# Softmax sums from matmuls against a block of ones, and staged rows of x, in a five-stage decoder kernel

## The chip, the core and the metric

One Trainium2 chip, one of its cores. The metric is the device time of one execution in microseconds (us). The kernel runs as one program with five stages, one after the other.

## What is computed

The program is two decoder layers over x of 2048 rows by 512: self-attention, cross-attention and a ternary FFN, then latent attention, axial cross-attention and a quantised FFN, each followed by a residual sum and a layer norm. The rows are taken as B = 8 sequences of S = 256 positions. The change touches the transposed reading of x in stages 2 to 4 and the attention of stage 4, of which this is the reference:

```python
q = (x @ Wq).reshape(b, n, N_HEADS, HEAD_DIM)          # 32 heads of 16
k, v = jnp.split(ctx @ Wkv, 2, axis=-1)
...
q = apply_axial_rope(q, pos_map)
k = apply_axial_rope(k, ctx_pos_map)
logits = jnp.einsum('bqhd,bkhd->bhqk', q, k) * scale
w = jax.nn.softmax(logits, axis=-1)
attn = jnp.einsum('bhqk,bkhd->bqhd', w, v)
return attn.reshape(b, n, N_HEADS * HEAD_DIM) @ Wout + bout
```

## The kernel before

Each engine has its own instruction stream, and streams meet at semaphores. `x` stays in SBUF over all stages. A stage opens its own tiles, and all engines meet at its end. Stages are: `opening_stage`, `ternary_ffn_stage` (stage 2, tiles s2), `latent_attention_stage` (stage 3), `axial_attention_stage` (stage 4, about 1982 to 2566 us) and `quantised_ffn_stage`.

In stages 2, 3 and 4 TensorE transposes the rows of the next sequence straight out of `core.x`, 2 blocks of 128 rows (`x_over`, `rows_over` with of = "x"), and ScalarE copies the transposes out of PSUM.

Stage 4 goes over the 8 sequences in `steps_of(b)`, each 32 steps n, one for each head, in which every engine issues its work in an order written out by hand. At step n TensorE issues, in this order: `greatest` (scores of head n, queries in rows, only for the row maximum, into one of two banks `a_ps`), `rows_over` (transposes into `t_ps`), `scores` (of head n - 11, keys in rows, with the maximum already subtracted through extra columns), `outputs` where n is a multiple of 4, and `project` (the projections of queries, keys, values and outputs, over one bank `f_ps`, at the steps Q_AT = 10, 14; K_AT = 19, 21; V_AT = 12, 13; Y_AT = 16, 18). Before it may write the maximum scores of head n, VectorE must have reduced those of head n - 2. ScalarE takes the exponentials (L1838) and the transposes out of `t_ps`. GpSimd splits rotated queries and keys into high and low parts (`split`), group by group, when all rotations of the next sequence are done.

A group is 8 heads; g = 0 to 3. `outputs(b, m)` is one "quad": four heads of group g = m // 2 with parity e = m % 2, whose results go to partitions 0, 32, 64 and 96 of `o_ps`, columns e * 256 onward. The stationary matrix is `v` of 32 columns, 16 values and 16 ones, so rows 16 to 31 of each strip are the softmax sums:

```python
mm = pe.matmul(o_ps[32 * pair:32 * pair + 32, e, :], v[:, k, GH * g + 2 * pair + e, :],
               pT[:, 4 * e + pair, k, :], start=(k == 0), stop=(k == QT - 1))
```

VectorE takes a group's result over in four instructions. At step 21 + 8g (OUT_LAG, modulo 32) `turned_outputs` (L1953) transposes `o_ps` in blocks of 32 by 32 into SBUF, so that positions lie in partitions, and frees `o_ps` (`o_out`). One step later come `sums_of_outputs` (L1959: reciprocal of 16 columns, ahead of that step's maximum), `scaled_outputs` (L1964: product, right after the maximum) and `outputs_back` (L1970: transpose into `oT`, at the end of the step). The first quad of a group waits for `o_out`, the output projection for `oT_full`. `values` (L1923) copies projected values into `v`. `rotate` (L1908 to L1915) rotates queries and keys. The layer norm of the previous sequence stands at the steps 24, 26 and 28 (LN_AT), its small steps on 128x2 at L52 to L56.

## Time and profile before

| | |
|---|---|
| Time, median of 3 runs | 2795.32 us (2794.37 to 2799.2) |
| Time of the profiled execution | 2795.32 us |
| Its span | 2793.5 us |
| Instructions | 40584 |
| Mean granted TensorE clock | 0.962 |
| Busy, TensorE / VectorE / ScalarE / GpSimd | 87% / 62% / 44% / 10% |

Busy is the share of the span in which an engine works on at least one instruction. A matmul on 32-bit floats shows as two records. The idle time before a group of instructions is given with what ended it.

### The profile page before, as it was taken

The numbers are of one execution on the slowest core, as the hardware profiler recorded it, in microseconds if no ns is written. First come the engines' busy times: TensorE is split into PE (matmuls) and PEld (weight loads), VectorE is DVE, ScalarE is ACT, GpSimd is POOL, SyncE is SP. The second block draws the span as 40 slices with busy tenths as digits, with TensorE's granted clock in tenths as the row PEclk, the third lists the DMA queues.
The fourth block names the chain that finished last, engine by engine and source line by source line (L and its number), as shares of the span: only waits on it lengthen the run. The fifth ranks groups of instructions, "written<-read, shape, count | busy, mean of one in ns | idle before, by whom it ended". The sixth has DMA issues, their size and how long they took to land. (4 is left out here: it accounts for less than half of the span.)

```text
span 2793.5 us, 40584 instructions
## 1 busy us (share of the span) xinstructions
PE 2419.5 (87%) x14706; PEld 1886.5 (68%) x14722; DVE 1732.2 (62%) x5047; ACT 1233.2 (44%) x2998; POOL 292.4 (10%) x773
## 2 busy tenths in 40 slices
PE   5879999999992899989999999999598888886597
PEld 3668999999882899757766766676365555553354
DVE  6655767667786566544554454455366666666797
ACT  2434544545444121143543453444265555554675
POOL 3221000000000000000000000000121111110244
PEclk8999999999996999999999999999799999998799
DMA  4101211211103200000000000000100000001200
GB/s 162 61 23 38 73 35 35 79 36 58 53 9 122 106 1 1 2 1 1 1 1 1 1 1 1 1 1 1 53 5 5 5 5 5 5 5 56 88 27 31
DMA packets 41445, 83.29 MB, mean 30 GB/s; under 512 B 4768, under 2 KB 18080, under 8 KB 40096
## 3 DMA queue, kind: packets, MB, share of 16 engines
q1 hardware_dynamic: 41248, 80.70, 8.2%
q8 instruction: 119, 1.95, 0.3%
q14 instruction: 78, 0.64, 0.1%
HBM read 72.30 MB, written 8.39 MB: 29 GB/s over the span
## 5 line engine op out<-in xcount | busy, mean ns | idle before, releaser
L1941 DVE TENSOR_REDUCE s_nmax<-s_a_ps 128x2 f32<-128x512 f32 x256 | 172.3, 683 | 170.2 <-PE s_a_ps L1733 166.5
L651 ACT ACTIVATE s_p<-s_ms,s_nmax 128x256 f32<-128x256 f32 x256 | 128.5, 503 | 192.3 <-DVE s_nmax L754 192.3
L754 DVE CUSTOM_DVE_ANT_0 s_ms<-s_s_ps,s_bias 128x256 f32<-128x256 f32 x256 | 98.2, 422 | 176.2 <-PE s_s_ps L529 175.7
L1351 ACT ACTIVATE l_wo_w<-l_wo_w,s_nmax 128x128 f32<-128x128 f32 (+1 forms) x256 | 114.4, 447 | 197.7 <-DVE s_nmax L1446 196.9
L512 PE MATMUL s_q_ps<-s_xT,s_wh 128*128 128x256 f32 x1024 | 190.0, 286 | 0.0
L1194 PE MATMUL s_s_ps<-l_wqb_w,s_lT 128*128 128x512 f32 x384 | 175.7, 597 | 16.0 <-DVE l_wo_w L1416 15.3
L904 PE MATMUL s_h_ps<-s_xh,s_t 128*128 128x256 f32 x704 | 173.6, 285 | 8.7 <-DVE s_xl L989 8.7
L1838 ACT ACTIVATE s_pT<-s_s_ps 128x512 f32<-128x512 f32 x256 | 151.8, 607 | 49.4 <-PE s_s_ps L1746 47.1
L562 PE MATMUL s_y_ps<-s_wh,s_oT 128*128 128x512 f32 x512 | 173.5, 400 | 0.0
L904 PE MATMUL s_h_ps<-s_xl,s_t 128*128 128x256 f32 x704 | 173.1, 284 | 0.0
L1733 PE MATMUL s_a_ps<-s_kTz,s_qTx 128*128 128x256 f32 x512 | 138.6, 354 | 39.1 <-DVE s_nmax L1941 37.9
L512 PEld LDWEIGHTS s_q_ps<-s_xT,s_wh 128*128 128x128 f32 x1024 | 165.8, 194 | 6.0 <-issue 0.5
L1446 DVE CUSTOM_DVE_ANT_0 l_wo_w<-s_s_ps,s_bias 128x128 f32<-128x128 f32 (+1 forms) x256 | 81.0, 354 | 117.8 <-PE s_s_ps L1235 115.2
L1733 PEld LDWEIGHTS s_a_ps<-s_kTz,s_qTx 128*128 128x128 f32 x512 | 84.6, 195 | 95.6 <-DVE s_nmax L1941 49.8
L512 PE MATMUL s_q_ps<-s_xT,s_wl 128*128 128x256 f32 x512 | 146.0, 285 | 0.0
L904 PEld LDWEIGHTS s_h_ps<-s_xh,s_t 128*128 128x128 f32 x704 | 135.4, 192 | 14.1 <-DVE s_xl L989 9.2
L904 PEld LDWEIGHTS s_h_ps<-s_xl,s_t 128*128 128x128 f32 x704 | 135.5, 192 | 2.6
L952 ACT ACTIVATE s_u<-s_h_ps,s_scale 128x256 f32<-128x256 f32 x88 | 41.9, 477 | 207.5 <-PE s_h_ps L904 207.5
L1194 PEld LDWEIGHTS s_s_ps<-l_wqb_w,s_lT 128*128 128x128 f32 x384 | 71.0, 190 | 89.5 <-issue 65.1
L646 ACT CAST s_qT<-s_q_ps 128x512 fp32r<-128x512 f32 x64 | 37.7, 589 | 208.9 <-PE s_q_ps L512 208.9
L529 PE MATMUL s_s_ps<-s_kT,s_qT 128*128 128x256 f32 x768 | 116.6, 288 | 13.7 <-DVE s_qT L759 13.2
L1431 DVE COPY l_wo_w<-s_s_ps 128x128 f32<-128x128 f32 x64 | 18.7, 292 | 176.1 <-PE s_s_ps L1194 175.6
(297 smaller groups left out, 6497.6 us busy)
## 6 DMA issues: line engine op xcount, KB each, us to landing
s_x_raw<-kept SPq DMA_DIRECT2D x24, 512.0 KB, 3.3
s_c_in<-in_ctx_T SPq DMA_DIRECT2D x32, 256.0 KB, 2.7
l_wqb_w<-in_l_xwq SPq DMA_DIRECT2D x4, 1024.0 KB, 7.5
l_wqb_w<-in_l_xwo SPq DMA_DIRECT2D x4, 1024.0 KB, 10.3
kept<-s_x_raw SPq DMA_DIRECT2D x8, 512.0 KB, 2.7
l_wo_w<-in_l_wo SPq DMA_DIRECT2D x1, 4096.0 KB, 15.0
s_raw<-in_l_w1T SPq DMA_DIRECT2D x2, 2048.0 KB, 10.4
s_raw<-in_l_w2T SPq DMA_DIRECT2D x2, 2048.0 KB, 22.1
```

The lines of the kernel that those rows point to most:

```text
L512: mm = pe.matmul(q_ps[:, j % 2 * S:(j % 2 + 1) * S], weight(of, "q", k, slice(j * HD, (j + 1) * HD)), xT[:, u % 2, by, k, :], start=(k == ...
L529: mm = pe.matmul(s_ps[:, h % 2, q * S:(q + 1) * S], qT[:, of, h % 4, q * P:(q + 1) * P], kT[:, u % 2, by, h % PER // 2, :], start=(n == 0) ...
L562: mm = pe.matmul(y_ps[:, q, :], oT[:, of, h % 4, q * P:(q + 1) * P], weight(by, "o", j, slice(0, D)), start=(j == 0 and n == 0), stop=(j = ...
L651: act.activation(p[:, h % PR, q, :], ms[:, h % 2, q, :], ACT.Exp, scale=-1.0, bias=nmax[:, h % PR, q:q + 1], accum_out=den[:, h % PR, q:q ...
L754: dve.tensor_tensor_reduce(ms[:, h % 2, q, :], s_ps[:, h % 2, q * S:(q + 1) * S], bias[:, h // PER % B, :], -SCALE, 3.0e38, ALU.add, ALU.m ...
L904: mm = pe.matmul(h_ps[:, f % 2, n * S:(n + 1) * S], t[:, k, f * P:(f + 1) * P], xp[:, k, :], start=(k == 0 and xp is xh), stop=(k == DK - ...
L1194: mm = pe.matmul(t, lT[:, k, q * P:(q + 1) * P], wqb_sb[:, k, chunk * 512:(chunk + 1) * 512], start=(k == 0), stop=(k == QL - 1))
L1351: act.activation(p[:, h % PR, q, 0:(q + 1) * P], ms[:, h % 2, q, 0:(q + 1) * P], ACT.Exp, scale=-1.0, bias=nmax[:, h % PR, q:q + 1], accum ...
L1446: last = dve.tensor_tensor_reduce(ms[:, h % 2, q, 0:n], s_ps[:, at[1], q * S:q * S + n], bias[:, S - n:S], -SCALE, 3.0e38, ALU.add, ALU.mi ...
L1733: mm = pe.matmul(a_ps[:, n % 2, q * S:(q + 1) * S], qTx[:, g % 2, pair, q * P:(q + 1) * P], kTz[:, GH * g + 2 * pair + e, :], start=True, ...
L1838: act.activation(pT[:, j % GH, :, :], s_ps[:, j % 2, :].rearrange("p (k n) -> p k n", k=QT), ACT.Exp).then_inc(s_out, 1)
L1941: dve.tensor_reduce(nmax[:, g % 2, :, 2 * pair + e], a_ps[:, n % 2, :].rearrange("p (q k) -> p q k", q=QT), AX_X, ALU.max, negate=True).th ...
```

## The change

In stages 2, 3 and 4 GpSimd first copies the rows of a sequence into a tile `xs` of fixed place, and TensorE transposes from there. The copy for sequence b waits until ScalarE has emptied the transposes of sequence b - 1 (`xs_free`), and TensorE waits for the copy (`xs_full`). In stage 4, `rows_of(b + 1)` stands behind the split of group 1.

In stage 4 `v` holds, for an even head, 16 values and 16 zeros, for an odd head 16 zeros and 16 values. A new tile `one` holds ones in the same halves. Both heads of a pair are summed in PSUM into one strip: values into `o_ps[.., 0, :]`, softmax sums into `o_ps[.., 1, :]`. Each quad now issues 16 matmuls. VectorE takes a reciprocal of the 256 columns of sums out of PSUM (step 21 + 8g, after that step's maximum) and, one step later and at the end of the step, multiplies them with the values into `oT`. The two transposes are gone, and `o_out`, now given by the product, frees `o_ps` and releases the output projection too.

Stages 2 and 3 get the same edits; those of stage 2 are shown, with all of stage 4:

```diff
@@ -875,6 +877,14 @@
             for weight in ahead_behind:
                 weight.load(sp)
+        @block.gpsimd
+        def _(pool):
+            for b in range(0, B):
+
+                pool.wait_ge(xs_free, b + 1)
+                core.apart(pool)
+                pool.tensor_copy(xs[:, :, :], core.x[:, bass.ds(b * QT, QT), :]).then_inc(xs_full, 1)
+
         @block.tensor
         def _(pe):
             for n in range(3):
@@ -883,12 +893,12 @@
                 pe.matmul(m_ps[:, n:n + 1], core.ones[:, :], mag[:, n:n + 1], start=True, stop=True).then_inc(mag_full, 1)
                 pe.wait_ge(scaled, n + 1)
             def x_over(b):
+                pe.wait_ge(xs_full, b + 1)
                 for q in range(QT):
                     pe.wait_ge(a_out, b * QT + q + 1)
                     for k in range(DK):
-                        mm = pe.transpose(a_ps[:, q, k * P:(k + 1) * P], core.x[:, b * QT + q, k * P:(k + 1) * P],
-                                          core.ident[:, :])
+                        mm = pe.transpose(a_ps[:, q, k * P:(k + 1) * P], xs[:, q, k * P:(k + 1) * P], core.ident[:, :])
                     mm.then_inc(a_full, 1)
             def round_of(b, more):
@@ -943,6 +954,8 @@
                     act.wait_ge(a_full, b * QT + q + 1)
                     act.copy(xh[:, :, q * P:(q + 1) * P],
                              a_ps[:, q, :].rearrange("p (k n) -> p k n", k=DK)).then_inc(a_hi, 1)
+
+                act.sem_inc(xs_free, 1)
             def round_of(b, more):
                 for f in range(FT):
@@ -1574,11 +1600,10 @@
         qTm = m.sb("qTm", [P, 2, PAIRS, S], F32R)
         kTz = m.sb("kTz", [P, H, S], F32R)
         v = m.sb("v", [P, QT, H, 2 * HD])
+        one = m.sb("one", [P, 2, 2 * HD])
         nmax = m.sb("nmax", [P, 2, QT, GH])
         pT = m.sb("pT", [P, GH, QT, S])
-        turned = m.sb("turned", [P, 2, S // 32, 2 * HD])
-        rden = m.sb("rden", [P, 2, S // 32])
-        scaled = m.sb("scaled", [P, S // 32, 2, HD])
+        rden = m.sb("rden", [P, S])
         oT = m.sb("oT", [P, G, S])
         r = m.sb("r", [P, QT, D])
         w = m.norm_tiles()
@@ -1631,9 +1656,19 @@
         @block.gpsimd
         def _(pool):
+            def rows_of(b):
+
+                pool.wait_ge(xs_free, b + 1)
+                core.apart(pool)
+                pool.tensor_copy(xs[:, :, :], core.x[:, bass.ds(b * QT, QT), :]).then_inc(xs_full, 1)
+
             pool.memset(blank[:, :], 0.0).then_inc(fixed, 1)
+            rows_of(0)
             pool.tensor_copy(identr[:, :], core.ident[:, :])
-            pool.memset(v[:, :, :, :], 1.0)
+            pool.memset(v[:, :, :, :], 0.0)
+            for e in range(2):
+                for part in range(2):
+                    pool.memset(one[:, e, part * HD:(part + 1) * HD], 1.0 if e == part else 0.0)
             pool.wait_ge(fixed, 1)
             n = G * QT * GH
             for rows in (qx, kx):
@@ -1669,6 +1704,8 @@
                             cp = pool.tensor_tensor(low, rot[:, which, q, heads, :], to[:, :, 0, :].bitcast(F32),
                                                     ALU.subtract)
                     cp.then_inc(x_full, 1)
+                    if g == 1 and has(b, "next"):
+                        rows_of(b + 1)
                 step.end()
             split(0)
@@ -1680,17 +1717,19 @@
         def _(pe):
             def rows_over(b, at, bank, of, g, q):
-                if of == "m":
+                if of == "x":
+                    pe.wait_ge(xs_full, b + 1)
+                elif of == "m":
                     pe.wait_ge(max_full, b * G + g + 1)
-                elif of != "x":
+                else:
                     pe.wait_ge(x_full, b * G + g + 1)
                 pe.wait_ge(t_out, at + 1)
                 for k in range(4):
                     to = t_ps[:, bank, k * P:(k + 1) * P]
                     if of == "x":
-                        mm = pe.transpose(to, core.x[:, b * QT + q, k * P:(k + 1) * P], core.ident[:, :])
+                        mm = pe.transpose(to, xs[:, q, k * P:(k + 1) * P], core.ident[:, :])
                     else:
                         rows = (kx if of == "k" else qx)[:, g, q, 2 * k:2 * k + 2, :]
                         mm = pe.transpose(to.bitcast(F32R), rows, identr[:, :])
@@ -1705,7 +1744,7 @@
                     pe.wait_ge(c_full, b * 16 + 16)
                 if of == "y" and q == 0:
-                    pe.wait_ge(oT_full, b * G + G)
+                    pe.wait_ge(o_out, b * G + 1 + G)
                 over, weights, blocks = {"q": (xT, wq_sb, DK), "k": (cT, wk_sb, CK), "v": (cT, wv_sb, CK),
                                          "y": (oT, wo_sb, G)}[of]
@@ -1757,9 +1796,14 @@
                     pe.wait_ge(o_out, b * G + g + 1)
                 for k in range(QT):
-                    for pair in range(PAIRS):
-                        mm = pe.matmul(o_ps[32 * pair:32 * pair + 32, e, :], v[:, k, GH * g + 2 * pair + e, :],
-                                       pT[:, 4 * e + pair, k, :], start=(k == 0), stop=(k == QT - 1))
+                    for part in range(2):
+                        for pair in range(PAIRS):
+                            ones_or_values = one[:, e, :] if part else v[:, k, GH * g + 2 * pair + e, :]
+
+
+                            mm = pe.matmul(o_ps[32 * pair:32 * pair + 32, part, :], ones_or_values,
+                                           pT[:, 4 * e + pair, k, :], start=(e == 0 and k == 0 and part == 0),
+                                           stop=(e == 1 and k == QT - 1 and part == 1))
                 mm.then_inc(pv_done, 1)
             def steps_of(b):
@@ -1818,6 +1863,9 @@
                 cols = slice(q * P, (q + 1) * P)
                 if of == "x":
                     act.copy(xT[:, :, cols], t).then_inc(t_out, 1)
+                    if q == QT - 1:
+
+                        act.sem_inc(xs_free, 1)
                 elif of == "k":
                     heads = slice(GH * g, GH * (g + 1), 2)
@@ -1920,7 +1968,8 @@
                     dve.wait_ge(pv_done, b * QUADS + 2)
                 t = f_ps[:, :].rearrange("p (h d) -> p h d", h=H)
-                dve.tensor_copy(v[:, q, :, 0:HD], t).then_inc(f_out, 1)
+                dve.tensor_copy(v[:, q, 0::2, 0:HD], t[:, 0::2, :])
+                dve.tensor_copy(v[:, q, 1::2, HD:2 * HD], t[:, 1::2, :]).then_inc(f_out, 1)
                 if q == QT - 1:
                     dve.sem_inc(c_free, 1)
@@ -1947,40 +1996,20 @@
                     dve.wait_ge(high_in, b * G + g + 1)
                     dve.tensor_tensor(low, nmax[:, g % 2, :, :], high.bitcast(F32), ALU.subtract).then_inc(max_full, 1)
-            def turned_outputs(b, g):
+            def sums_of_outputs(b, g):
+
                 dve.wait_ge(pv_done, b * QUADS + 2 + 2 * g + 2)
-                dve.transpose(turned[:, :, :, :].rearrange("p e j c -> p (e j c)"),
-                              o_ps[:, :, :].rearrange("p e s -> p (e s)")).then_inc(o_out, 1)
-
-            def sums_of_outputs(b, g):
-
-                dve.wait_ge(o_out, b * G + g + 2)
-                dve.reciprocal(rden[:, :, :], turned[:, :, :, HD]).then_inc(rden_in, 1)
+                dve.reciprocal(rden[:, :], o_ps[:, 1, :]).then_inc(rden_in, 1)
             def scaled_outputs(b, g):
-
                 dve.wait_ge(rden_in, b * G + g + 1)
-                dve.tensor_tensor(scaled[:, :, :, :].rearrange("p j e d -> p e j d"), turned[:, :, :, 0:HD],
-                                  rden[:, :, :].unsqueeze(3).broadcast_to([P, 2, S // 32, HD]), ALU.mult).then_inc(scaled_in, 1)
-
-            def outputs_back(b, g):
-
-                dve.wait_ge(scaled_in, b * G + g + 1)
-                dve.transpose(oT[:, g, :], scaled[:, :, :, :].rearrange("p j e d -> p (j e d)")).then_inc(oT_full, 1)
+                dve.tensor_tensor(oT[:, g, :], o_ps[:, 0, :], rden[:, :], ALU.mult).then_inc(o_out, 1)
             def steps_of(b):
-                def take(of, n, at):
-
-                    whose = "prev" if n < at else "here"
-                    if n % 8 == at % 8 and has(b, whose):
-                        of(b + shift[whose], (n - at) % H // 8)
-
                 for n in range(H):
-                    take(sums_of_outputs, n, OUT_LAG + 1)
                     if has(b, "here"):
                         greatest(b, n)
-                    take(scaled_outputs, n, OUT_LAG + 1)
                     for whose, of, q in f_turns.steps[n - 1] if n else []:
                         if has(b, whose):
                             at = f_turns.at(b, (whose, of, q))
@@ -1990,8 +2019,10 @@
                                 values(b, at, q)
                             else:
                                 sums(b - 1, at, q)
-                    take(turned_outputs, n, OUT_LAG)
-                    take(outputs_back, n, OUT_LAG + 1)
+                    for at, take in ((OUT_LAG, sums_of_outputs), (OUT_LAG + 1, scaled_outputs)):
+                        whose = "prev" if n < at else "here"
+                        if n % 8 == at % 8 and has(b, whose):
+                            take(b + shift[whose], (n - at) % H // 8)
                     if has(b, "prev"):
                         if n == LN_AT[0]:
                             row_statistics(core, step, dve, r, w)
```

In stage 4 the tile `xs` and the semaphores `xs_full` and `xs_free` are declared, and ScalarE raises `xs_free` by 1 at the start, as in the other stages.

## Rows read from the trace of the kernel before

**Rows 1.** The page, busy us, share of the span and instructions of each engine.

```profile
PE 2419.5 (87%) x14706; PEld 1886.5 (68%) x14722; DVE 1732.2 (62%) x5047; ACT 1233.2 (44%) x2998; POOL 292.4 (10%) x773
```

**Rows 2.** Busy times, stretch of stage 4: us, PE, PEld, DVE, ACT, POOL, PEclk, DMA, GB/s.

```profile
2110.00:2440.00 330.00, 283.77 (x1966) 188.78 (x1965) 224.55 (x499) 172.93 (x320) 65.27 (x180) 0.97 0.01 4
```

**Rows 3.** Groups by line, same stretch: xcount | busy us, mean ns | idle us <-releasers.

```profile
L1761 PE MATMUL s_o_ps<-s_pT,s_v 128*32 128x256 f32 x624 | 43.8, 400 | 0.0
...
L1953 DVE STREAM_TRANSPOSE s_turned<-s_o_ps 128x512 f32<-128x512 f32 x19 | 13.4, 706 | 0.0
L1970 DVE STREAM_TRANSPOSE s_oT<-s_scaled 128x256 f32<-128x256 f32 x19 | 8.4, 442 | 0.3
...
L1964 DVE TENSOR_TENSOR s_scaled<-s_turned,s_rden 128x256 f32<-128x256 f32 x19 | 7.8, 412 | 0.0
...
L1923 DVE COPY s_v<-s_f_ps 128x512 f32<-128x512 f32 x8 | 5.5, 682 | 0.0
...
L1959 DVE RECIPROCAL s_rden<-s_turned 128x16 f32<-128x16 f32 x19 | 4.8, 254 | 0.7
...
L1908 DVE TENSOR_TENSOR s_rt<-s_f_ps,s_sincos 128x256 f32<-128x256 f32 x10 | 4.2, 416 | 0.0
```

**Rows 4.** Waits, same stretch: waiting <- releaser: us, times, longest us.

```profile
DVE s_nmax L1941 <- PE s_a_ps L1733: 99.9, 53, 3.7
...
PE s_a_ps L1733 <- DVE s_nmax L1941: 26.7, 29, 2.0
...
PE s_f_ps L1714 <- DVE s_v L1923: 7.6, 8, 1.1
```

**Rows 5.** Timeline of TensorE, one sequence: start us, us, instruction [idle before <-releaser].

```profile
2240.76 1.98 PE L1714 MATMUL s_f_ps<-s_wv,s_cT 128*128 128x512 f32 x4 [0.78 <-DVE s_v L1923]
...
2251.29 3.67 PE L1714 MATMUL s_f_ps<-s_wo,s_oT 128*128 128x512 f32 x8 [0.94 <-DVE s_ru L1911]
...
2264.71 0.42 PE L1761 MATMUL s_o_ps<-s_pT,s_v 128*32 128x256 f32 x4
...
2272.94 0.51 PE L1733 MATMUL s_a_ps<-s_kTz,s_qTx 128*128 128x256 f32 x2 [1.20 <-DVE s_nmax L1941]
...
2281.15 0.51 PE L1733 MATMUL s_a_ps<-s_kTz,s_qTx 128*128 128x256 f32 x2 [0.39 <-DVE s_nmax L1941]
...
2285.20 0.47 PE L1733 MATMUL s_a_ps<-s_kTz,s_qTx 128*128 128x256 f32 x2 [0.81 <-DVE s_nmax L1941]
...
2296.10 0.48 PE L1733 MATMUL s_a_ps<-s_kTz,s_qTx 128*128 128x256 f32 x2 [0.36 <-DVE s_nmax L1941]
...
2304.74 1.07 PE L1761 MATMUL s_o_ps<-s_pT,s_v 128*32 128x256 f32 x16
2305.74 1.98 PE L1714 MATMUL s_f_ps<-s_wv,s_cT 128*128 128x512 f32 x4
```

**Rows 6.** Timeline of VectorE in the same sequence.

```profile
2268.81 0.69 DVE L1941 TENSOR_REDUCE s_nmax<-s_a_ps 128x2 f32<-128x512 f32 x1 [0.20 <-PE s_a_ps L1733]
...
2282.91 0.69 DVE L1941 TENSOR_REDUCE s_nmax<-s_a_ps 128x2 f32<-128x512 f32 x1
...
2284.42 0.63 DVE L1941 TENSOR_REDUCE s_nmax<-s_a_ps 128x2 f32<-128x512 f32 x1
...
2290.46 0.69 DVE L1941 TENSOR_REDUCE s_nmax<-s_a_ps 128x2 f32<-128x512 f32 x1 [0.71 <-PE s_a_ps L1733]
```

**Rows 7.** Groups by line, whole span, VectorE: the reciprocals of stage 3.

```profile
L1472 DVE RECIPROCAL s_den<-s_den 128x2 f32<-128x2 f32 x128 | 20.5, 160 | 3.1 <-ACT l_wo_w L1351 3.1
```

**Rows 8.** Single lines: durations ns min/median/max; GpSimd's cast, norm steps of stage 4.

```profile
L394 POOL CAST s_cT<-s_c_in x32: 609/728/824, 27.2 to 772.4; 128x512 fp32r<-128x512 f32 x32
...
L54 DVE SCALAR_TENSOR_TENSOR s_nt<-s_rstd x21: 160/309/383, 2138.3 to 2538.7; 128x2 f32<-128x2 f32 x21
```

**Rows 9.** Timeline of stage 3, first VectorE instruction after transposed rows are emptied (1295.17 us).

```profile
1298.92 0.69 DVE L1488 TENSOR_TENSOR s_ol<-s_o_ps,s_oh 128x512 fp32r<-128x512 f32 x1 [4.73 <-ACT s_oh L1364]
```

**Rows 10.** Waits from 1978 to 2045 us, the start of stage 4.

```profile
PE s_f_ps L1714 <- DMA s_wo<-in_l_xwo: 11.4, 1, 11.4
```

More of the change, by code:

```diff
@@ L1133, in _ @@
                                base=P, pattern=[[-1, S]], channel_multiplier=1).then_inc(bias_full, 1)
+            for b in range(0, B):
+                pool.wait_ge(xs_free, b + 1)
+                core.apart(pool)
+                pool.tensor_copy(xs[:, :, :], core.x[:, bass.ds(b * QT, QT), :]).then_inc(xs_full, 1)
         def a_turn(b, use):
@@ L1161, in x_over @@
             def x_over(b, at, q):
+                pe.wait_ge(xs_full, b + 1)
                 t = a_bank(at)
                 for k in range(DK):
-                    mm = pe.transpose(t[:, k * P:(k + 1) * P], core.x[:, b * QT + q, k * P:(k + 1) * P], core.ident[:, :])
+                    mm = pe.transpose(t[:, k * P:(k + 1) * P], xs[:, q, k * P:(k + 1) * P], core.ident[:, :])
                 mm.then_inc(a_full, 1)
@@ L1633, in _ @@
         def _(pool):
+            def rows_of(b):
+                pool.wait_ge(xs_free, b + 1)
+                core.apart(pool)
+                pool.tensor_copy(xs[:, :, :], core.x[:, bass.ds(b * QT, QT), :]).then_inc(xs_full, 1)
             pool.memset(blank[:, :], 0.0).then_inc(fixed, 1)
+            rows_of(0)
             pool.tensor_copy(identr[:, :], core.ident[:, :])
-            pool.memset(v[:, :, :, :], 1.0)
+            pool.memset(v[:, :, :, :], 0.0)
+            for e in range(2):
+                for part in range(2):
+                    pool.memset(one[:, e, part * HD:(part + 1) * HD], 1.0 if e == part else 0.0)
             pool.wait_ge(fixed, 1)
```

13 lines of the change are left out of this document (12 added, 1 removed).

## The prediction

> **What bounds the kernel now.** I read the page's busy shares first [rows 1]. TensorE is busy for 87% of the span, so anything that adds matmuls is suspect, but a share over five stages says little about one of them. The change works almost wholly in the fourth stage, the axial attention, so I took the busy times of a steady stretch of it next, 2110 to 2440 us [rows 2]. The first value projection of two sequences starts at 2240.76 and 2305.74 [rows 5], so one takes 65.0 us and the stretch holds 5.08 of the eight. TensorE's granted clock is 0.97 there, practically the upper of its two levels (2.4 GHz), so the durations are those of a warm engine. TensorE is busy for 283.8 of 330 us and idle for 46.2, which is 9.1 us a sequence. VectorE is busy for 224.6 and idle for 105.4, or 20.8 us a sequence. ScalarE and GpSimd have more room. Then the groups by line [rows 3] give the prices, and the waits [rows 4] say who holds whom: VectorE waits 99.9 us for the row-maximum scores, TensorE waits 26.7 us for VectorE to free their bank. So neither engine is the bound all the way: they take turns. Where the turns change has to be read from the timeline [rows 5, 6].
>
> I number the steps of a sequence 0 to 31, as the loop `for n in range(H)` does. A "quad" (`outputs`) stands at n = 0, 4, 8 ... 28. In the sequence of [rows 5] n = 20 is the quad at 2264.71. VectorE has no wait between the one of 0.20 us before 2268.81 and the one of 0.71 before 2290.46 [rows 6], that is from n = 22 to about n = 3: in it stand the rotation, the layer norm, and two groups' outputs. From n = 0 on TensorE sets the pace, with a few short waits such as the 0.36 us before 2296.10 [rows 5].
>
> **The added matmuls.** A quad is 8 matmuls, shown as 16 records (624 for 39 quads [rows 3]) in waves of four that start together, one per 32-column strip: the first wave of four ends after 0.42 us, all sixteen after 1.07, and the next operation starts 1.00 us after the first (2304.74 and 2305.74) [rows 5]. Later waves add (1.07 - 0.42)/3 = 0.216 us each. The change puts 8 more matmuls of the same shape into a quad, again four strips side by side, so four more waves: 4 x 0.216 = 0.86 us. There are 64 quads, 55 us if nothing absorbed it. From both sides: not under 0 (waits swallow all), and if the four strips did not run together, 16 x 0.216 = 3.46 us a quad instead of 0.86.
>
> **VectorE's outputs.** Per group (32 of them) four instructions go: the transpose out of PSUM 706 ns, the reciprocal of 16 columns 254, the scaling 412, the transpose back 442, together 1.81 us [rows 3]. Two come: a product of 128x256 with one operand in PSUM, priced by the rotation's product from PSUM at 416 ns [rows 3], and a reciprocal of 128x256 from PSUM, which no row has. Bounds: the pace of any other instruction of that size, 0.42 us; and the slope of reciprocals themselves, 160 ns for 2 columns [rows 7] against 254 for 16 [rows 3], so 6.7 ns a column and 0.16 + 254 x 0.0067 = 1.86 us. (The whole 254/16 per column is excluded: two columns would take 32 ns.) Between the product of 256 columns at 416 ns and the copy of 512 at 682 lie 1.0 ns a column, so the 6.7 is the reciprocal's own; I take 1.7, near the upper bound. A group then costs 2.12 for 1.81: +0.3 us of VectorE.
>
> The copy of the values, 682 ns x16, becomes two of 128x256, each 0.42 by the same product row, issued about 0.33 apart as the rotation's are: +0.14 us each time.
>
> **What it does, step by step.** A shift is what TensorE's next step moves.
> n = 16: the output projection behind this quad waited 0.94 us for the rotation [rows 5], which the quad does not feed: 0.
> n = 20 to 22: the score matmul for n = 22 comes 0.86 later, and VectorE waited for the one before by 0.20 [rows 6]; the reciprocal in between ends about as late. But behind it one product stands where scaling and back-transpose stood (-0.43). Left: +0.5.
> n = 24 and 28: TensorE waited 1.20 and 0.39 us for VectorE behind them [rows 5], and VectorE is the one without a pause: 0 more.
> n = 29, 30: the reciprocal stands ahead of the maximum of n = 30, where transpose plus small reciprocal stood (the two maxima start 1.51 us apart [rows 6]): 1.7 for 0.96, and the wait before n = 0, 0.81 us at 2285.20 [rows 5], shows that this maximum is what TensorE needs: +0.76.
> n = 0, n = 4, n = 8, n = 12: no wait behind the quad: +0.86 each.
> n = 5, 6: the same exchange, with the wait of 0.36 at 2296.10 [rows 5]: +0.76.
> n = 13, 14: TensorE waits for the value copies (7.6 us over 8 [rows 4]). Each is 0.14 longer, but the scaling no longer stands before the second (-0.33): -0.05.
> Sum: 0.5 + 0.76 + 0.76 + 4 x 0.86 - 0.05 = 5.4 us a sequence. The new release of the output bank, by the product at n = 22 instead of the transpose at n = 21, comes two steps before its next use at n = 24: free.
>
> **The copies `xs`.** Three stages get a GpSimd copy of 128x1024 per sequence. A cast of 128x512 took 609 to 824 ns [rows 8], so 1.2 us, at most 1.6. The copy is made when ScalarE has emptied the last transposes, a whole sequence before it is needed, so no one waits for it. In stage 3 VectorE is then idle for 4.73 us before 1298.92 [rows 9]; in stage 2 it works on an operand in PSUM; the first copies come while weights are prepared or loaded: in stage 4 TensorE waits 11.4 us for them behind its first transposes [rows 10], which two copies' time would not fill. 0 for both. In stage 4 the copy lands behind `split` of g = 1, about 2279, in the middle of the norm's small steps, in the stretch where VectorE has no pause. There a step took a median of 309 ns beside GpSimd, 160 at least [rows 8]. If one of them is held for the whole copy of 1.2 us, in which now 3 or 4 pass, it costs 0.8 us. From nothing to 1.6; I take 0.8. The 40 new waits of TensorE are on flags long raised: nothing (at most the shortest wait of [rows 5] each, 14 us).
>
> The 309 against 160 are the row. The Trainium skill (SBUF — State Buffer, "Who interferes with whom") says that a VectorE instruction with two SBUF inputs and a GpSimd instruction that reads SBUF exclude each other for the whole instruction. By that rule the 0.8 us are due in every sequence, 6 us in all; without it the sum is 2838.
>
> **Sum.** 8 x (5.4 + 0.8) = 50, less the norm that the first sequence doesn't have, 49 us. The profiled execution took 2795.32 us around a span of 2793.5, and 2795.32 is also the median of the three runs. 2795.3 + 49 = 2844.
>
> **The rivals.**
> (a) The reciprocal goes at copy pace, 0.42 us. Then n = 29, 30 gives -0.54 and n = 5, 6 only the -0.36 of its wait: 3.8 us a sequence, 2826. For it: nothing but the missing row. Chance 0.13.
> (b) The reciprocal is dearer than its slope, some 2.3 us, 2855: chance 0.10.
> (c) TensorE's waits do not absorb n = 16, 20, 24 and 28, since two score banks couple the engines closely: +2.9 us a sequence, 2868. Chance 0.14.
> (d) The strips do not run together in the longer order: 64 x 2.6 = 166 more, 3010. Against it: the order keeps four different strips next to each other. 0.04.
> (e) TensorE's waits absorb everything. They are 9.1 us a sequence against 6.9 added. Then only VectorE's +0.3 counts, some 2800, no change. Against it: half of the quads have no wait behind them. 0.06.
> (f) Faster: VectorE is the bound all through the stage, and what it is relieved of comes off the time. That decides if the new reciprocal is under 1.3 us (1.81 - 0.42 - 0.07). At 0.42 a group saves 0.98, a sequence 3.6, and the time is 2766. For it: the stretch without a pause. Against: 20.8 us idle in 65. 0.05.
>
> **How the numbers follow.** The forecast has 0.48. Leaving out (d), (e), (f), 0.15 together, the range is from below (a) to (c): 2820 to 2868. A measurement of this kernel tells 0.2%, 5.6 us, from no change. Faster has (f) and a little of (e), 0.06; no change most of (e), 0.05; slower 0.89.
>
> **What would show it.** Right: 32 records of `s_o_ps` in a quad and 1.86 us to the next operation; a reciprocal of 1.6 to 1.9 us; the wait before n = 8 up from 0.36 to about 1.1; a period of 71 us for 65; stages 2 and 3 unchanged to 1 us; a norm step of over 1 us beside the copy in stage 4. Wrong: a reciprocal far from 1.7; a wait of TensorE for `xs`; a quad of other than 1.86; a period that grows by 9.

## The result and the profile after

The changed kernel takes 2846.5 us (median of 4 runs, 2844.41 to 2847.32) against 2797.26 (4 runs, 2794.37 to 2799.47). The ratio is 1.0175, 95% interval 1.0157 to 1.0194, so it is slower. The forecast was 2844 in a range of 2820 to 2868, and slower with a chance of 0.89. The profiled execution of the changed kernel took 2840.75 us around a span of 2839.0.

Two page rows of the kernel after, the busy shares and the costliest group of stage 2 (busy us, mean ns | idle us before it):

```profile
PE 2462.5 (87%) x15730; PEld 1914.1 (67%) x15746; DVE 1754.2 (62%) x4999; ACT 1234.1 (43%) x2998; POOL 318.5 (11%) x801
...
L914 PE MATMUL s_h_ps<-s_xh,s_t 128*128 128x256 f32 x704 | 173.0, 284 | 9.3 <-DVE s_xl L1002 9.3
```

TensorE is busy for 43 us more than in [rows 1], with 1024 records more: 64 quads, 16 records each. Its share is 87% in both, and this says nothing of where the 46 us of span went. Stage 2 waits 9.3 us in its main group, where it waited 8.7. Stage 3 lasts 799.14 us, it lasted 799.96. Stage 5 lasts 220.3, it lasted 220.6. Stage 4 lasts 639.4 us where it lasted 591.2, so the whole difference, 48.2 us, lies in it. (It also starts 2.4 us earlier in this profile. The first stage, whose code did not change, gives 1.6 us of that, which is the size of the scatter between single executions.)

Stage 4 can be cut at the start of the row-maximum scores of n = 0 of each of the eight sequences. Head: 42.6 us, now 42.8. First sequence: 52.8, now 55.8. The six after it together: 415.7, now 449.2. The last one with its drain: 80.2, now 91.7. So 0.2 + 3.0 + 33.5 + 11.5 = 48.2 us.

Windows of the kernel after, five sequences from the third on (us, busy times with counts, granted clock, DMA share, GB/s):

```profile
2152.80:2527.00 374.20, 326.65 (x2680) 214.78 (x2681) 245.87 (x486) 178.64 (x330) 69.52 (x184) 1.00 0.01 5
```

TensorE is idle for 47.6 us of 374, or 9.5 a sequence. The undisturbed sequence of before is 68.60 us long (three of the middle ones are, by 68.57 to 68.61), and that of after 74.66 (two are; two more take 74.95 and 74.97, by a longer n = 28). TensorE's idle time is thus about what it was, and the length grew by 6.06 us.

Groups by line of the kernel after, 2120 to 2500 us (columns as in [rows 3]):

```profile
L1804 PE MATMUL s_o_ps<-s_pT,s_v 128*32 128x256 f32 x640 | 51.2, 391 | 6.8 <-DVE s_oT L2007 6.8
L1804 PE MATMUL s_o_ps<-s_pT,s_one 128*32 128x256 f32 x640 | 50.3, 385 | 0.0
...
L2003 DVE RECIPROCAL s_rden<-s_o_ps 128x256 f32<-128x256 f32 x20 | 35.0, 1748 | 0.0
...
L2007 DVE TENSOR_TENSOR s_oT<-s_o_ps,s_rden 128x256 f32<-128x256 f32 x20 | 8.2, 412 | 0.0
...
L1663 POOL COPY s_xs<-x 128x1024 f32<-128x1024 f32 x5 | 5.2, 1036 | 0.0
...
L1971 DVE COPY s_v<-s_f_ps 128x256 f32<-128x256 f32 x10 | 4.2, 415 | 0.0
L1972 DVE COPY s_v<-s_f_ps 128x256 f32<-128x256 f32 x10 | 4.1, 415 | 0.0
```

The price that no row of before had is the 1748 ns of the large reciprocal. The forecast took 1.7. The product is 412 ns, the two value copies 415 each, the copy of `xs` 1036 (the forecast took 1.2 us). One group of outputs costs VectorE 1.748 + 0.412 = 2.16 us for 1.81.

Waits of the kernel after, same stretch (waiting <- releaser: us, times, longest):

```profile
DVE s_nmax L1990 <- PE s_a_ps L1772: 124.5, 71, 3.7
...
PE s_a_ps L1772 <- DVE s_nmax L1990: 25.1, 20, 2.0
```

TensorE still waits for the same release as in [rows 4], but in fewer and longer waits: 20 of 1.3 us in 380 us, where there were 29 of 0.9 in 330. And the 6.8 us ahead of L1804 in the groups are new. The timeline shows both.

TensorE's timeline in the kernel after, one sequence from n = 24 on, whose n = 0 starts at 2378.43:

```profile
2363.89 0.64 PE L1804 MATMUL s_o_ps<-s_pT,s_v 128*32 128x256 f32 x8 [1.36 <-DVE s_oT L2007]
...
2373.61 0.50 PE L1772 MATMUL s_a_ps<-s_kTz,s_qTx 128*128 128x256 f32 x2 [1.96 <-DVE s_nmax L1990]
...
2378.43 0.47 PE L1772 MATMUL s_a_ps<-s_kTz,s_qTx 128*128 128x256 f32 x2 [1.56 <-DVE s_nmax L1990]
...
2379.06 0.64 PE L1804 MATMUL s_o_ps<-s_pT,s_v 128*32 128x256 f32 x8
2379.52 0.61 PE L1804 MATMUL s_o_ps<-s_pT,s_one 128*32 128x256 f32 x8
2379.95 0.61 PE L1804 MATMUL s_o_ps<-s_pT,s_v 128*32 128x256 f32 x8
2380.38 0.61 PE L1804 MATMUL s_o_ps<-s_pT,s_one 128*32 128x256 f32 x8
2380.93 0.51 PE L1772 MATMUL s_a_ps<-s_kTz,s_qTx 128*128 128x256 f32 x2
...
2391.88 0.48 PE L1772 MATMUL s_a_ps<-s_kTz,s_qTx 128*128 128x256 f32 x2 [1.12 <-DVE s_nmax L1990]
```

A quad is 32 records now, and the next operation follows 2380.93 - 2379.06 = 1.87 us after its first, where it was 1.00 [rows 5]: +0.87. The wait of 0.81 before n = 0 has become 1.56, and the 0.36 before n = 8 has become 1.12.

VectorE's timeline of the same sequence:

```profile
2358.64 1.75 DVE L2003 RECIPROCAL s_rden<-s_o_ps 128x256 f32<-128x256 f32 x1
2360.60 0.69 DVE L1990 TENSOR_REDUCE s_nmax<-s_a_ps 128x2 f32<-128x512 f32 x1 [0.20 <-PE s_a_ps L1772]
...
2363.32 0.42 DVE L2007 TENSOR_TENSOR s_oT<-s_o_ps,s_rden 128x256 f32<-128x256 f32 x1
...
2370.37 0.94 DVE L55 TENSOR_TENSOR s_nt<-s_nt,s_var 128x2 f32<-128x2 f32 x1
...
2375.99 1.75 DVE L2003 RECIPROCAL s_rden<-s_o_ps 128x256 f32<-128x256 f32 x1
2377.65 0.63 DVE L1990 TENSOR_REDUCE s_nmax<-s_a_ps 128x2 f32<-128x512 f32 x1
```

And GpSimd's at the same time:

```profile
2370.26 1.03 POOL L1663 COPY s_xs<-x 128x1024 f32<-128x1024 f32 x1
```

At 2363.32 stands the product that frees the output bank: it ends at 2363.74, and the quad of n = 24 starts 0.15 us later, after its new wait of 1.36. At 2370.37 a step of two columns takes 0.94 us. It begins 0.11 us after the copy and ends with it. At 2375.99 the reciprocal holds the maximum behind it until 2377.65, and TensorE's scores for n = 0 come 0.78 after that: this is the wait of 1.56.

The sequence step by step. Each number is the time from the row-maximum scores of n to those of n + 1, the median of the third to the seventh sequence. The forecast's column has its terms.

```
n           before    after   change   forecast
0             1.64     2.50    +0.86      +0.86
3             1.40     1.47    +0.07       0
4             3.24     4.11    +0.87      +0.86
5 to 7                         +0.76      +0.76
8             1.64     2.51    +0.87      +0.86
12            3.35     4.21    +0.86      +0.86
13, 14        9.26     9.04    -0.22      -0.05
16            5.68     5.68     0          0
20            2.33     3.19    +0.86   |
24            3.20     4.22    +1.02   |  together +1.3
25            1.22     0.94    -0.28   |  (0.5 and the
26            2.23     1.14    -1.09   |  held step 0.8)
28            3.82     4.47    +0.65   |
29 to 31                       +0.75      +0.76
all          68.60    74.66    +6.06      +6.2
```

The last row is an undisturbed sequence. The medians above it add up to +5.98: in the two sequences of 74.66 n = 30 is 0.08 longer than its median.

### The profile page after: what moved, and what is told of

The parts are those of the page before. It is cut to its first block and busy times, and to the rows that moved or that the text cites. A ratio compares the mean times of both kernels' runs of the same rounds, so it can differ in the third digit from the quotient of the medians.

```text
span 2839.0 us, 42702 instructions
## 1 busy us (share of the span) xinstructions
PE 2462.5 (87%) x15730; PEld 1914.1 (67%) x15746; DVE 1754.2 (62%) x4999; ACT 1234.1 (43%) x2998; POOL 318.5 (11%) x801
```

## The experiments

Each time stands beside that of the kernel before, measured together with it, and each ratio has its 95% interval. "A sequence" is an undisturbed middle one, as above: 68.60 us before, 74.66 after.

**The two halves of the change.** One kernel has the copies alone, in three stages, with the outputs as before:

```diff
+            rows_of(0)
...
+                    if g == 1 and has(b, "next"):
+                        rows_of(b + 1)
...
-                        mm = pe.transpose(to, core.x[:, b * QT + q, k * P:(k + 1) * P], core.ident[:, :])
+                        mm = pe.transpose(to, xs[:, q, k * P:(k + 1) * P], core.ident[:, :])
```

> Only the GpSimd copies xs in stages 2, 3 and 4; the outputs of stage 4 are as before. By the step-by-step reading the copies are hidden in stages 2 and 3 and cost 0.8 us in each of seven sequences of stage 4, where one small step of the layer norm is held for the length of a copy while VectorE has no pause: +5.6 us, about 2802, ratio 1.002, and a norm step of about 0.9 us in each sequence. Rival 1: the copies are free, 2796 and ratio 1.000. Rival 2: they also cost in stage 2, where TensorE waits for the low part of x: the idle time before the first matmul of a round grows from 8.7 us by up to 8 us, total up to 2810.

Measured: 2804.32 against 2795.73 us, 1.0024 (1.0015 to 1.0033). A sequence takes 69.4, +0.8. The step of n = 28 grew from 3.82 to 4.49. The single line of L55 in this kernel (ns min/median/max):

```profile
L55 DVE TENSOR_TENSOR s_nt<-s_nt,s_var x21: 160/379/946, 2140.0 to 2547.1; 128x2 f32<-128x2 f32 x21
```

The longest such step is 946 ns: the copy alone does it, without the new outputs.

The other kernel has the new outputs alone, and the transposes read `core.x` as before:

```diff
-                        mm = pe.transpose(to, xs[:, q, k * P:(k + 1) * P], core.ident[:, :])
+                        mm = pe.transpose(to, core.x[:, b * QT + q, k * P:(k + 1) * P], core.ident[:, :])
```

> Only the new outputs of stage 4; TensorE transposes out of core.x in all stages as before. By the step-by-step reading 5.4 us a sequence, +43 us, about 2840, ratio 1.0155. Rival: all added matmuls count and nothing else does (64 x 0.86 = 55 us), then the copies gave 6 us back: 2851. If both edits simply add, this run and the copies alone sum up to the whole change, +49.

Measured: 2843.47 us, 1.0166 (1.015 to 1.0182). A sequence takes 73.92, +5.3. In an undisturbed sequence the two halves add up, 0.8 + 5.3 = 6.1 for 6.06. In the whole time they come to 6.7 + 46.4 = 53 us for 49, which the intervals do not tell apart. In this kernel's profile three sequences have a slow quad at n = 0 (4.05, 3.87 and 4.13 us for 2.50); the clock, below, says why.

**The matmuls alone.** The kernel before, with every matmul of the outputs issued twice into the same sum. (Its output holds numerator and denominator twice, so the quotient is the same.)

```diff
                 for k in range(QT):
-                    for pair in range(PAIRS):
+                    for again in range(2):
+                        for pair in range(PAIRS):
...
-                                       pT[:, 4 * e + pair, k, :], start=(k == 0), stop=(k == QT - 1))
+                                           pT[:, 4 * e + pair, k, :], start=(k == 0 and again == 0),
+                                           stop=(k == QT - 1 and again == 1))
```

> The kernel before with every output matmul issued twice in a row of four strips (values and sums both double, so their ratio stays). VectorE's work is that of before. By the step-by-step reading the four more waves count in full at n = 0, 4, 8 and 12, by 0.65 at n = 20 and not at n = 16, 24 and 28: 4.1 us a sequence, +33 us, about 2829. Rival: TensorE is the bound all through the stage, every quad counts, 64 x 0.86 = +55 us, 2851. Rival: TensorE's waits (9 us a sequence) swallow all, 2797.

Measured: 2829.91 us, 1.0119 (1.0103 to 1.0134): +34 of the 55 that 64 times 0.86 would be. Waits of this kernel, 2101 to 2466 us (26.7 us in 330 before [rows 4]):

```profile
PE s_a_ps L1733 <- DVE s_nmax L1943: 19.9, 29, 1.2
```

A sequence takes 72.95, +4.35. n = 24 keeps its length of 3.20, since the wait behind it fell from 1.20 to 0.33 and took in the whole 0.87, and n = 28 grew by only 0.23. So TensorE's waits take in what lies ahead of them, as far as they reach.

**The reciprocal's price.** In the changed kernel a plain copy stands in the place of the reciprocal. This kernel leaves out the division: the outputs are multiplied by the sums.

```diff
-                dve.reciprocal(rden[:, :], o_ps[:, 1, :]).then_inc(rden_in, 1)
+                dve.tensor_copy(rden[:, :], o_ps[:, 1, :]).then_inc(rden_in, 1)
```

> The changed kernel with a plain copy of the sums in place of the reciprocal, so the outputs are scaled by the sums instead of by their inverse. It prices the reciprocal's length alone: 1.75 us becomes about 0.42. By the step-by-step reading n = 29/30 and n = 5/6 give back 1.3 and 1.1 us a sequence and the rest stays: -19 us against the changed kernel, about 2827. Rival: all of the cost is TensorE's added waves and the reciprocal hides: 2846 as the changed kernel. Rival: VectorE is the bound all through: 32 x 1.33 = -43 us, 2804.

Measured: 2825.93 us, 1.0096 (1.0079 to 1.0112). The copies of this kernel, whole span:

```profile
L2003 DVE COPY s_rden<-s_o_ps x32: 411/414/425, 2067.3 to 2589.5; 128x256 f32<-128x256 f32 x32
```

1748 - 414 = 1334 ns are the divide's own. Four a sequence are 5.3 us of VectorE's time, and the sequence gets only 2.1 shorter (72.57). The steps of n = 7 and n = 31 shrink, from 1.80 and 2.30 to 0.67 and 1.02, where the maximum behind the reciprocal is what TensorE waits for, and n = 8 grows by 0.3. Elsewhere the reciprocal is hidden.

**The copy's place.** In the changed kernel and, apart from it, in the kernel with the copies alone, stage 4 issues the copy at the start of `split`, ahead of the wait for the rotation, and so away from the norm:

```diff
                 step.round(b)
+                if has(b, "next"):
+                    rows_of(b + 1)
                 for g in range(G):
...
-                    if g == 1 and has(b, "next"):
-                        rows_of(b + 1)
```

> The changed kernel, but in stage 4 the copy for the next sequence is made at the start of split, before it waits for the rotations, where VectorE has idle time and works on PSUM. If the copies cost only because a norm step is held while VectorE has no pause, this gives back all they cost there: about -6 us against the changed kernel, about 2840, ratio 1.0160 to the kernel before, and no norm step over 0.45 us. Rival: the copies cost elsewhere (stage 2, or by the new waits of TensorE): 2846, unchanged.

> The kernel before with the copies xs alone, in stage 4 made at the start of split. If the copies cost only by holding a norm step of stage 4, this is the time of the kernel before within 2 us (ratio 1.000, steady sequences of 68.6 us), where the copies behind group 1 gave ratio 1.0024. Rival: waits for xs or the work in stage 2 cost: ratio above 1.001 with steady sequences of 68.6 us and longer stages 2 or 3.

With the copies alone: 2799.3 against 2797.76 us, 1.0005 (0.9997 to 1.0014), and a sequence of 68.69. The copies in that place cost nothing that can be told from the noise. In the changed kernel: 2845.19 against 2798.06 us, 1.017 (1.0155 to 1.0185), which can't be told from the change's own 1.0175. That expectation missed. The single line of L55 in the changed kernel with the early copy:

```profile
L55 DVE TENSOR_TENSOR s_nt<-s_nt,s_var x24: 160/236/388, 2145.8 to 2618.3; 128x2 f32<-128x2 f32 x24
```

No step is held any more (388 ns at most), n = 28 takes 3.85 for 4.47, and a sequence 73.97 for 74.66. But the quad of n = 0, 2.50 us long in six of the seven sequences of the changed kernel, takes 4.12, 3.94 and 4.70 in three of seven here. One of them, TensorE's timeline and the window of 4 us around it:

```profile
2228.13 0.47 PE L1772 MATMUL s_a_ps<-s_kTz,s_qTx 128*128 128x256 f32 x2 [1.56 <-DVE s_nmax L1990]
...
2228.95 1.08 PE L1804 MATMUL s_o_ps<-s_pT,s_v 128*32 128x256 f32 x8
2229.80 1.08 PE L1804 MATMUL s_o_ps<-s_pT,s_one 128*32 128x256 f32 x8
```

```profile
2228.00:2232.00 4.00, 3.87 (x36) 2.01 (x36) 1.88 (x5) 0.60 (x1) 0.00 (x0) 0.57 0.00 0
```

The mean granted clock is 0.57 there, and 0.50 from 2228.5 to 2231.9, the lower of the two levels (1.2 of 2.4 GHz). The groups of eight records of the quad take 1.08 us for 0.64. The fall comes 0.4 us behind the wait of 1.56.

**That wait, filled.** The same kernel, but the scores of n = 31, which TensorE issues just ahead of the wait, are issued six times over and write the same values:

```diff
-                for k in range(QT):
-                    mm = pe.matmul(s_ps[:, n % 2, k * S:(k + 1) * S], kTz[:, GH * g + 2 * pair + e, k * P:(k + 1) * P],
-                                   qTm[:, g % 2, pair, :], start=True, stop=True)
+                for again in range(6 if n == H - 1 - LAG else 1):
+                    for k in range(QT):
+                        mm = pe.matmul(s_ps[:, n % 2, k * S:(k + 1) * S], kTz[:, GH * g + 2 * pair + e, k * P:(k + 1) * P],
+                                       qTm[:, g % 2, pair, :], start=True, stop=True)
```

> The changed kernel with the early copy, whose time did not fall although its steady sequence is 0.7 us shorter; three of its sequences had a granted clock near 0.57 for the quad after the 1.56 us wait before n = 0. Here the scores of step n = 31 are issued six times over, which fills 1.2 us of that wait with matmuls that change nothing. If TensorE's pause is what lets the clock fall, no quad at n = 0 is slow and the time falls by 1.5 us for each of some three sequences: about 2840, against 2845. Rival: the clock falls whatever TensorE does in that wait: 2845, and slow quads in some sequences still.

Measured: 2839.8 against 2797.76 us, 1.0144 (1.013 to 1.0157). The timeline at the same place, and its window:

```profile
2226.94 1.59 PE L1786 MATMUL s_s_ps<-s_qTm,s_kTz 128*128 128x256 f32 x12
2228.89 0.47 PE L1772 MATMUL s_a_ps<-s_kTz,s_qTx 128*128 128x256 f32 x2 [0.37 <-DVE s_nmax L1991]
...
2229.53 0.64 PE L1805 MATMUL s_o_ps<-s_pT,s_v 128*32 128x256 f32 x8
```

```profile
2228.00:2232.00 4.00, 3.63 (x47) 2.39 (x45) 2.70 (x8) 1.19 (x2) 0.00 (x0) 1.00 0.01 4
```

The clock is 1.00, all seven quads of n = 0 take 2.50 us, and a sequence is as long as before the filling (73.98). Ten matmuls that compute nothing new save 2845.19 - 2839.80 = 5 us. So this is where the gain of the early copy had gone, for the most part. The filling reaches only this wait: one sequence still has a slow quad at n = 24 (5.82 us for 4.22). The changed kernel with the wait filled and the copy in its old place was not run.

**The norm moved.** The stretch without a pause is VectorE's norm beside two groups' outputs and the rotation. In this kernel, made from the one before, the norm of a sequence runs one sequence later, in the room between n = 4 and 14, and the last one behind the loop:

```diff
-    LN_AT = (24, 26, 28)
+    LN_AT = (4, 9, 14)
...
+                    if b >= 2 and n in LN_AT:
+                        norm_of(b - 2, LN_AT.index(n))
...
             steps_of(B)
+            for part in range(3):
+                norm_of(B - 1, part)
```

> The kernel before, but the layer norm of stage 4 stands one sequence later at n = 4, 9 and 14, where VectorE is idle for 2.7 to 3.7 us at a time, instead of at n = 24, 26 and 28. If VectorE is the bound from n = 22 to 31, the four waits of TensorE there (1.20, 1.21, 0.39 with 1.43 of slower clock behind, 0.57 and 0.81 us) shrink by most of their length: -3.5 to -4.5 us a sequence, some -28 us, about 2768. Rival: the maxima and rotations alone hold TensorE there, or the norm now holds n = 5 and 10: within 5 us of 2796.

Measured: 2774.85 against 2798.06 us, 0.9918 (0.9904 to 0.9933). A sequence takes 64.97 for 68.60. It beats both kernels. A sequence gains 3.63, within the 3.5 to 4.5 expected, but the whole gain of 23 us is less than the 28 expected. In the profiles the six middle sequences gain 25.1 us (3.6 of them by the clock, below), and the last one with its drain takes 3.5 more, where the last norm now stands behind the loop. The waits of TensorE ahead of n = 27, 29, 31 and 0 (1.21, 1.82, 0.57 and 0.81 us) are gone. The one behind the quad of n = 24 stays:

```profile
2332.65 0.51 PE L1733 MATMUL s_a_ps<-s_kTz,s_qTx 128*128 128x256 f32 x2 [1.19 <-DVE s_nmax L1941]
```

The same move in the changed kernel, and in the one with the matmuls issued twice:

> The changed kernel with the layer norm moved in the same way. The step-by-step reading says that the added waves of n = 24 and 28 (and the length of the reciprocal at n = 29/30 less) were hidden by VectorE's layer norm. With the norm gone that cover is gone: the change costs more on top of the moved norm than its 49 us, some 7 us a sequence, +55 us, about 2768 + 55 = 2823. Rival: the cover was not the norm, the difference between the two with moved norm is 49 us as before or less.

> The kernel before with the layer norm moved to n = 4, 9 and 14 and every output matmul issued twice. Without the moved norm the doubling cost 4.35 us a sequence in steady state, as VectorE covered n = 24 and 28. If the layer norm is that cover, the four more waves of n = 28 now count too and those of n = 24 fall into the wait of 1.19 us behind them: 4 x 0.86 + 0.86 + 0.86 = 5.2 us a sequence, +41 us against the kernel with only the norm moved (2775), about 2816. Rival: the cover was not the norm, +34 us, 2809.

With the change: 2825.39 us, 1.0105 (1.0088 to 1.0121). The change costs 50.5 us on top of the moved norm, about as much as without it (49), and not the 55 expected. A sequence takes 71.57, which is +6.6 for +6.06, so in the steady part the cost did grow, in the direction expected. In the profiles the six middle sequences pay 38.7 us for 33.5, and the last one with its drain 7.8 for 11.5. With the matmuls twice: 2808.31 against 2797.76 us, 1.0036 (1.0022 to 1.005). They cost 33.5 us, again what they cost without the move (34), and 2816 was expected. In the steps, n = 28 pays its 0.86 in full there (2.80 for 1.94), where it paid 0.23, and the sequence grows by 4.76 for 4.35. So part of what took matmuls in was the norm's wait at n = 28. The wait behind n = 24 takes them in without the norm too. Against eight times 5.2, the profiles place the missing 8 us: the first sequence grew by only 1.6, the six middle ones by 27.9 for 31.2 (1.0 of it by a slower clock in the kernel with the norm moved alone), the last with its drain by 3.9.

**The order of the strips.** The forecast held it against its rival (d), that the four strips would not run together, that neighbours in the order are always four different strips. Here they are not: the loops are exchanged, so values and sums of one strip stand next to each other.

```diff
-                    for part in range(2):
-                        for pair in range(PAIRS):
+                    for pair in range(PAIRS):
+                        for part in range(2):
```

> The changed kernel with the two loops of a quad exchanged: the values and the sums of one strip follow one another before the next strip. If the four strips run together only because neighbouring matmuls go to different ones, a quad takes longer: four records in a row go to one strip and only at a change of strip do two overlap, so about 13 slots of 0.216 us a k-block pair instead of 8 waves in all, up to twice that; +1 to +3.6 us a quad, two thirds of it on the path: 2890 to 3000. Rival: TensorE takes them together in any order: 2846, and 1.86 us from a quad to the next operation.

Measured: 2845.34 us, 1.0171 (1.0156 to 1.0186). There is no cost at all, and 2890 to 3000 was expected. TensorE's timeline of one quad:

```profile
2331.94 0.66 PE L1804 MATMUL s_o_ps<-s_pT,s_v 128*32 128x256 f32 x8
2332.39 0.64 PE L1804 MATMUL s_o_ps<-s_pT,s_one 128*32 128x256 f32 x8
2332.83 0.65 PE L1804 MATMUL s_o_ps<-s_pT,s_v 128*32 128x256 f32 x8
2333.26 0.65 PE L1804 MATMUL s_o_ps<-s_pT,s_one 128*32 128x256 f32 x8
```

There are eight waves of about 0.216 us as in the changed kernel, and the quad lasts 1.90 us up to the next operation for 1.87. The four strips of a wave start 13 ns apart instead of 6.6.

## Why the prediction held, and what in it did not

**The matmuls** came as forecast: 0.86 to 0.87 us a quad at n = 0, 4, 8, 12 and 20. The kernel with the matmuls twice isolates them: 34 of 55 us arrive at the end. n = 16 is free, as forecast.

The trace does not bear the estimate out, and the measurement decides: between 16 and 256 columns lie (1748 - 254)/240 = 6.2 ns a column. By rival (a), a reciprocal at copy pace, the forecast would have been 2826, and the experiment with a copy there gives 2825.93 (2820.8 to 2827.8 in single runs, so that the figures meet so closely is luck). The choice between the bounds was therefore worth about 20 us, and the slope decided it rightly.

**The exchange at n = 5 to 7 and 29 to 31** is right in place and size: the waits became 1.12 and 1.56, and each of the two stretches grew by 0.75 to 0.76. (1.7 less 0.96 is 0.74; the text has 0.76, which changes nothing.)

**n = 20 to 28** is right in sum (+1.16 by the medians, for +1.3) and wrong in its parts. "The new release of the output bank ... free" failed. The product that gives the release stands in VectorE's queue behind the six operations of the second rotation, so it ends 5.1 us after the reciprocal's start, and TensorE waits 1.36 us for it ahead of the quad of n = 24. The two steps between that I counted on are short ones, 1.24 and 0.53 us. With the copy in the reciprocal's place TensorE waits there just as long (1.35), so the length of the reciprocal is not what holds it. That the order of the queue is, is read from the timeline: no run moved the product. The new wait and the longer quad together (1.36 + 0.87) took the place of the wait of 1.20 behind the quad, hence +1.02 at n = 24. That came back, since the wait of 1.21 ahead of n = 27 is down to 0.14: there TensorE waited for a VectorE that does not depend on the quad. Likewise my +0.5 at n = 20 to 22 is +0.86 at n = 20, repaid at n = 25 and 26. And the 0.39 us that I took for the wait behind the quad of n = 28 [rows 5] is no ordinary one. It stands behind steps that ran at the lower clock, and the same wait is 1.82 or 1.83 us in four other sequences. Windows of the kernel before, those steps:

```profile
2276.60:2281.00 4.40, 4.16 (x32) 3.12 (x31) 4.02 (x13) 3.39 (x6) 4.24 (x13) 0.61 0.00 0
```

A wait of 0.39 could not have taken in 0.86, so "0 more" at n = 28 did not follow from the row shown. One of 1.82 could, and the matmuls alone cost 0.23 there.

**The values** gave -0.22 us, for -0.05. TensorE's waits for them are no longer than before ([rows 4], 7.6 us over 8; now 8.4 over 10).

**The copies** are hidden in stages 2 and 3, as forecast: the kernel with the copies early pays nothing for them that can be told from the noise. In stage 4 the held norm step was forecast at 0.8 us a sequence. It is 0.65 to 0.67 (the median step of n = 28 in the changed kernel, and with the copies alone) and 1.0 in two sequences of the changed kernel (4.83), with a copy of 1.04 us and not 1.2. The held step takes 0.94 us where over 1 was named as a sign. The Trainium skill (SBUF — State Buffer, "Who interferes with whom") says that a VectorE instruction with two SBUF inputs contends with a GpSimd instruction that reads SBUF. The trace agrees: the step, whose two inputs lie in SBUF, lasts as long as the copy (0.94 us, both ending together). A copy and a norm meet in the second to sixth sequence only, not in seven: the first has no norm, and the copy for the last sequence is made in the sixth. By the steps of n = 28 that is 4.1 us in the changed kernel (3.85 with the copy early against 4.47 to 4.83) and some 3.4 with the copies alone, where the time grew by 0.24% or 6.7 us (4 to 9 by the interval). In that profile the lower clock at n = 0 comes in four sequences for two.

**The length of a sequence** was wrong in my text: 65.0 us came from two value projections, at 2240.76 and 2305.74, that belong to different steps (n = 13 and n = 12). The true one is 68.6, and the idle time in it 9.6 us of TensorE and 21.9 of VectorE, for 9.1 and 20.8. Only the differences entered the sum, so the forecast did not suffer, but a check of "71 for 65" would have failed against the 74.66 for 68.60 that came.

**Eight times the steady sequence** was not how the sum came about either. The first sequence grew by 3.0 us only (it has no outputs and no norm of a sequence ahead of it), the last with its drain by 11.5, of which 1.5 is a slower clock at its n = 0. Together these are 2.1 us more than 2 x 6.2. The six between grew by 33.5 us where 6 x 6.2 is 37.2: six undisturbed ones would give 6 x 6.06 = 36.4. Most of the rest, 2.3 us, is the clock, below, which took more from these six in the profiled execution of before, and the last of the six has no copy in it (73.94 us). And the held step came in five sequences for the seven of the sum. That the errors nearly cancel is luck.

**The rivals.** (a) and (b) fall with the reciprocal's 1748 ns. (c), that waits absorb nothing, falls with n = 16 and with the matmuls alone, 34 us for 55. (e) falls with the same: +6.06 us a sequence where there are 9.5 idle. (f), VectorE as the bound, is refuted as a whole, since 5.3 us less of VectorE's work gave 2.1. In one stretch it holds: moving the norm out of it gave 3.6 a sequence. (d) did not come, but my reason against it was no reason. The strips run together in the other order too.

**The clock** stood nowhere in the forecast. The kernel before has it at the lower level in two of seven sequences from n = 30 to n = 1 (the step of n = 0 takes 2.99 us for 1.64, the sequence 1.8 us more). Windows of the kernel before, in the first of them:

```profile
2144.00:2148.00 4.00, 3.47 (x18) 2.41 (x21) 3.86 (x10) 2.25 (x5) 0.00 (x0) 0.50 0.00 0
```

There it falls 1.3 us behind the start of n = 29, which had waited 1.83 us, and so ahead of the wait before n = 0. The changed kernel has it twice. Once it is behind the wait before n = 0, in the last sequence (3.97 for 2.50). Once it is at n = 24 (5.87 for 4.22), behind the new wait for the release. TensorE's timeline and the window there:

```profile
2287.85 1.08 PE L1804 MATMUL s_o_ps<-s_pT,s_v 128*32 128x256 f32 x8 [1.35 <-DVE s_oT L2007]
```

```profile
2287.00:2291.00 4.00, 3.15 (x32) 1.57 (x32) 3.79 (x11) 0.14 (x1) 3.35 (x10) 0.61 0.02 6
```

In the profiled executions this cost the kernel before 3.6 us and the changed one 2.8, so it decides nothing between them. With the early copy, three slow quads at n = 0 cost 6.0 us, 3 more than in the changed kernel, and hid most of the 4 us that the step of n = 28 gives back. That filling the wait before n = 0 cures it there is shown by seven quads of seven and by 5 us in the time. Each kernel has one profiled execution, so how often the clock falls is known only roughly, and in which sequences it falls, with waits of equal length, stays open.

## What to carry to other kernels

For a missing price, draw the line through two durations of the same operation: here it gave 1.7 us where 1.75 came, and the pace of other instructions would have been 20 us off. Then read in the trace what stands in the queue ahead of the instruction that gives a release, since a count of loop steps does not show it, and look at the granted clock of each stretch from which a wait is read (0.39 us stood for 1.82 here), and of the stretch behind each wait that an edit makes longer or shorter. The engine that has no pause in one stretch may have room in another: moving its norm there gave 23 us, more than any part of this change could.

## What the runs showed of the hardware

- A reciprocal of 128x256 f32 out of PSUM took VectorE 1748 ns, one of 128x16 254, one of 128x2 160. A copy of 128x256 took 414.
- Matmuls of four 32-column strips run together at 0.216 us a wave of four. They do so even if two matmuls (four records) of one strip stand next to each other in program order: the strips then start 13 ns apart within a wave, 6.6 otherwise.
- GpSimd's copy of 128x1024 f32 within SBUF took 1.03 to 1.04 us, and a VectorE step of two SBUF operands beside it took 0.94 us, in place of 0.39 at most with the copy elsewhere.
- A wait of 1.56 us of TensorE was followed in some sequences by a granted clock of 0.57 over 4 us, with the same matmuls at 1.08 for 0.64 us, and one of 1.35 us by a clock of 0.61. With ten more matmuls in the first of these waits the clock was 1.00 and the kernel 5 us shorter.
